# Weights paced by stage 0's heads, the last stage's FFN in two passes, ScalarE's table loaded early

## What was changed

Four things change. The weights: GpSimd issues the first QK part when the third token tile has landed, the first V half (now in two transfers) when all tokens of stage 0 are transposed, two more QK parts when the first pair's copies have landed, and the rest one at a time behind the masks of stage 0's heads 0 to 12. The order of chains: stage 0 projects Q and K of pair 4 ahead of the second V half, and stage 1's first V half ahead of its Q and K. The waits for the copies of K and Q have one semaphore per pair instead of two in turn. Behind the last stage, SC, the eight activations, FC and WO run in two passes over 256 tokens. ScalarE runs one exponential on one column before its first work.

```diff
@@ -60,12 +60,12 @@
         C[min(n, len(C) - 1)][5].extend(side)
 
     if i == 0:
-        for u in (1, 2, 3):
+        for u in (1, 2, 3, 4):
             for k in range(2):
                 chain("QK", 0, u, k)
         for t in range(4):
             chain("V", 0, t, 1)
-        for u in (4, 5, 6, 7):
+        for u in (5, 6, 7):
             for k in range(2):
                 chain("QK", 0, u, k)
         lead = len(C)
@@ -82,22 +82,32 @@
         for t in range(4):
             for r in range(2):
                 chain("OP", epi, t, r)
+    if i == 0:
+        for t in range(4):
+            chain("V", nx, t, 0)
     if has_n:
         for u in range(3):
             for k in range(2):
                 chain("QK", nx, u, k)
-    if has_n:
+    if has_n and has_e:
         for t in range(2):
             chain("V", nx, t, 0)
     sc = len(C)
-    if has_e:
+    if i == nst:
+        for g in range(2):
+            chain("SC", epi, g)
+            chain("FC", epi, g)
+            for t in (2 * g, 2 * g + 1):
+                for r in range(2):
+                    H.append(("WO", epi, t, r, len(C), []))
+    elif has_e:
         chain("SC", epi)
     if has_n:
-        for t in range(2, 4):
+        for t in range(2 if has_e else 4, 4):
             chain("V", nx, t, 0)
         for k in range(2):
             chain("QK", nx, 3, k)
-    if has_e:
+    if has_e and i < nst:
         chain("FC", epi)
         for t in range(4):
             for r in range(2):
@@ -135,6 +145,15 @@
             for h in range(2):
                 after(max(lead - 1, 0) + 2 * t + h if has_n else 0, ("XB", epi, t, h))
             after(op0 + 2 * t + 1, ("LS", epi, 1, t))
+    if i == nst:
+        for t in (1, 3):
+            after(op0 + 2 * t + 1, ("LR", epi, 1, t // 2))
+            for q in (t - 1, t):
+                after(op0 + 2 * t + 1, ("LN", epi, 1, q), ("T2", epi, q, 0))
+        for g in range(2):
+            for j in range(8):
+                after(sc + 2 * g, ("RE", epi, j, g))
+    elif has_e:
         after(op0 + 5, ("LR", epi, 1, 0))
         after(op0 + 6, ("LN", epi, 1, 0), ("T2", epi, 0, 0), ("LN", epi, 1, 1), ("T2", epi, 1, 0))
         after(min(op0 + 9, sc - 1), ("LR", epi, 1, 1))
...
-        s_s = s_xln[1][1][:, :].bitcast(F32)
+        s_s = [s_xln[1][1][:, :].bitcast(F32) for _ in range(nst - 1)] + [s_xln[0][1][:, :].bitcast(F32)]
...
+        s_warm = sb("s_warm", [128, 1], F32)
...
         xt_in = [sem(f"xlnT_from{k}") for k in range(2)]
         x2t_in = [sem(f"x2lnT_from{k}") for k in range(2)]
         ct_in = [sem(f"ct_from{k}") for k in range(2)]
-        q_in = [sem(f"q_from{k}") for k in range(2)]
-        k_in = [sem(f"k_from{k}") for k in range(2)]
+        q_in = [sem(f"q{u}_in") for u in range(NP)]
+        k_in = [sem(f"k{u}_in") for u in range(NP)]
         consts, init = sem("consts_in"), sem("init_done")
         ld_xl = [sem(f"xl{t}_in") for t in range(2)]
...
         ld_ow = [sem(f"ow{r}_in") for r in range(2)]
         ld_ffn, ld_row = sem("ffn_in"), sem("bias_rows_in")
         blk = st.enter_context(nc.Block())
+
+        def passes(i):
+
+            return 2 if i == nst - 1 else 1
+
+        def pass_tokens(i, g):
+            n = QB // passes(i)
+            return slice(g * n, (g + 1) * n)
+
+        def relus(i, g):
...
@@ -471,11 +505,11 @@
                         for hd in range(2):
                             for par in range(2):
                                 e.dma_start(dst[64 * par:64 * par + 64, :, hd, :],
-                                            src[64 * hd:64 * hd + 64, :, par, :]).then_inc(k_in[u % 2], 16)
+                                            src[64 * hd:64 * hd + 64, :, par, :]).then_inc(k_in[u], 16)
                     else:
                         c = slice(u * QB, (u + 1) * QB)
-                        e.dma_start(s_qx[0:64, c], s_q[64:128, c]).then_inc(q_in[u % 2], 16)
-                        e.dma_start(s_qx[64:128, c], s_q[0:64, c]).then_inc(q_in[u % 2], 16)
+                        e.dma_start(s_qx[0:64, c], s_q[64:128, c]).then_inc(q_in[u], 16)
+                        e.dma_start(s_qx[64:128, c], s_q[0:64, c]).then_inc(q_in[u], 16)
                 elif s.kind == "WO" and s.b == 1:
                     out_of_psum(w, ("WO", i, t, 0))
                     out_of_psum(w, ("WO", i, t, 1))
...
                 for c in range(s.c0, s.c1):
-                    mm = e.matmul(psF[f][0:rows, :], lhs(c), rhs(c), start=c == 0, stop=c == 7,
+                    mv = rhs(c)
+                    mm = e.matmul(psF[f][0:rows, 0:mv.shape[-1]], lhs(c), mv, start=c == 0, stop=c == 7,
                                   skip_group_check=True)
                     if c == 7:
...
                 if s.kind == "S":
                     _, h, k0, _, diag = rounds[a]
                     u, hd = divmod(h, 2)
-                    w.wait_ge(q_in[u % 2], 32 * (4 * i + u // 2 + 1))
-                    w.wait_ge(k_in[u % 2], 64 * (4 * i + u // 2 + 1))
+                    w.wait_ge(q_in[u], 32 * (i + 1))
...
                     if i == 0 and s.c0 == 0:
-                        w.wait_ge(ld_wv[b], 16)
+                        w.wait_ge(ld_wv[b], 32)
                     w.wait_ge(xt_in[a % 2], 32 * i + 16 * (a // 2 + 1))
                     chain(s, f, lambda c: s_xlnT[:, c * QB + a * 128:c * QB + (a + 1) * 128],
                           lambda c: s_wv[:, b * 4096 + c * 512:b * 4096 + (c + 1) * 512])
...
                           lambda c: s_ow[:, b * 4096 + c * 512:b * 4096 + (c + 1) * 512])
                 elif s.kind == "SC":
                     for k in range(2):
-                        w.wait_ge(x2t_in[k], 32 * (i + 1))
+                        w.wait_ge(x2t_in[k], 32 * i + (32 if passes(i) == 1 else 16 * (a + 1)))
                     w.wait_ge(ld_ffn, 48)
-                    ct = s_ct[i % 2]
-                    chain(s, f, lambda c: s_win[:, c * 128:(c + 1) * 128],
-                          lambda c: ct[:, c * QB:(c + 1) * QB])
+                    ct = s_ct[i % 2][:, :].rearrange("p (c t) -> p c t", c=8)[:, :, pass_tokens(i, a)]
+                    chain(s, f, lambda c: s_win[:, c * 128:(c + 1) * 128], lambda c: ct[:, c, :])
                 elif s.kind == "FC":
-                    w.wait_ge(relud, 8 * (i + 1))
-                    ct = s_ct[i % 2]
-                    chain(s, f, lambda c: s_fmat[:, c * 64:(c + 1) * 64],
-                          lambda c: ct[:, c * QB:(c + 1) * QB], rows=64)
+                    w.wait_ge(relud, relus(i, a))
+                    ct = s_ct[i % 2][:, :].rearrange("p (c t) -> p c t", c=8)[:, :, pass_tokens(i, a)]
+                    chain(s, f, lambda c: s_fmat[:, c * 64:(c + 1) * 64], lambda c: ct[:, c, :], rows=64)
                 elif s.kind == "WO":
-                    out_of_psum(w, ("FC", i, 0, 0))
+                    out_of_psum(w, ("FC", i, a * passes(i) // 4, 0))
                     e.matmul(psF[f], s_g[0:65, a * 128:(a + 1) * 128], s_wout[0:65, b * 512:(b + 1) * 512],
                              start=True, stop=True, skip_group_check=True).then_inc(full[f], 1)
                 elif s.kind == "BR":
-                    w.wait_ge(ld_ow[a], 16)
+                    w.wait_ge(ld_ow[a], 32)
                     w.wait_ge(ld_row, 32)
                     w.wait_ge(init, 1)
...
             act = on_act(s)
             if s.kind == "QK":
                 dst = s_kst[a % 2][:, :] if b else s_q[:, a * QB:(a + 1) * QB]
-                if b and 4 * i + a // 2:
-                    w.wait_ge(k_in[a % 2], 64 * (4 * i + a // 2))
+                if b and (i or a >= 2):
+                    w.wait_ge(k_in[(a - 2) % NP], 64 * (i if a < 2 else i + 1))
                 bias = s_bqk[:, a + 8 * b:a + 8 * b + 1]
                 w.wait_ge(consts, 16 * 6)
...
-                    e.tensor_scalar(s_s, psF[bank[key]], s_bin[:, 0:1], None,
+                    tk = pass_tokens(i, a)
+                    e.tensor_scalar(s_s[i][:, tk], psF[bank[key]][:, 0:tk.stop - tk.start], s_bin[:, 0:1], None,
                                     ALU.add).then_inc(free[bank[key]], 1)
...
-                    if i:
+                    if i and a == 0:
                         psum_ready(w, ("WO", i - 1, 3, 1))
                         psum_ready(w, ("WO", i - 1, 3, 0))
                     psum_ready(w, key)
-                    e.tensor_scalar(s_g[0:64, :], psF[bank[key]][0:64, :], s_b2[:, 0:1], None,
+                    tk = pass_tokens(i, a)
+                    e.tensor_scalar(s_g[0:64, tk], psF[bank[key]][0:64, 0:tk.stop - tk.start], s_b2[:, 0:1], None,
                                     ALU.add).then_inc(free[bank[key]], 1)
...
+            w.wait_ge(init, 1)
+            e.activation(s_warm[:, :], s_eps[:, 0:1], AF.Exp)
...
                 elif s.kind == "RE":
-                    out_of_psum(w, ("SC", i, 0, 0))
+                    out_of_psum(w, ("SC", i, b, 0))
                     w.wait_ge(consts, 16 * 6)
```

(67 more changed lines are left out.)

## The computation

```python
# attention, on layernorm(x)
qkv = encodings @ attn_w.T + attn_b
qkv = qkv.reshape(b, n, HEADS, 3 * HEAD).transpose(0, 2, 1, 3)
q, k, v = jnp.split(qkv, 3, axis=-1)
mask = jnp.arange(n)[:, None] <= jnp.arange(n)[None, :]
scores = jnp.einsum('bhki,bhqi->bhkq', k, q) / math.sqrt(HEAD)
probs = softmax(jnp.where(mask, scores, NEG_INF), axis=2)
combined = jnp.einsum('bhkq,bhkl->bhql', probs, v)
x = x + combined.transpose(0, 2, 1, 3).reshape(b, n, HIDDEN) @ out_w.T + out_b
# FFN, on layernorm(x): 64 channels, 16 units each
s = jnp.einsum('btd,dm->btm', x, Win) + bin_
h = relu(s[..., None] * W1 + b1)
g = jnp.einsum('btmh,mh->btm', h, W2) + b2
x = x + jnp.einsum('btm,md->btd', g, Wout) + bout
```

## Where the time went without the edit

| | before |
|---|---|
| median of 3 runs | 1924.74 us (1920.87 to 1927.96) |
| the profiled execution's own time | 1923.33 us |
| its span (slowest core) | 1921.8 us |
| TensorE matmuls busy | 1662.2 us, 86% |
| ScalarE busy | 1296.5 us, 67% |
| VectorE, GpSimd busy | 788.8 us, 41%; 488.6 us, 25% |
| all 8 weight loads of Q and K: issue to landing | 512 KB each, median 18.1 us |
| the two V loads, the two out projection loads | 1024 KB each, median 19.9 us and 39.4 us |

### Profiler output for the unedited kernel

How to read it: one execution, slowest core, us unless ns; L and a number is a source line. 1 busy time by engine, 2 the same in 40 slices (tenths; PEclk the granted TensorE clock), 3 DMA queues, 4 the chain that set the end, 5 groups by cost and what they waited for, 6 DMA issues and landing times.

```text
span 1921.8 us, 45323 instructions; the slowest of 8 cores (1911.6 to 1921.8 us)
## 1 busy us (share of the span) xinstructions
PE 1662.2 (86%) x15492; PEld 844.1 (44%) x15762; DVE 788.8 (41%) x1638; ACT 1296.5 (67%) x1729; POOL 488.6 (25%) x661
## 2 busy tenths in 40 slices
PE   2369999999899999999899999999898999987854
PEld 1134445444444445445444445445444445444421
DVE  3143434343374434344264534354255524431224
ACT  0126687787846688778845688778855678787951
POOL 1112413122142413113132423113123322213101
PEclk9689999999999999999999999999999999999977
DMA  8744544243174836154064725343245734331123
GB/s 168 124 85 112 122 121 107 49 134 78 38 173 92 170 86 143 41 124 102 21 163 97 182 62 167 54 117 93 38 125 119 165 78 137 77 89 45 19 67 105
DMA packets 331757, 196.53 MB, mean 102 GB/s; under 512 B 288975, under 2 KB 305359, under 8 KB 331024
## 3 DMA queue, kind: packets, MB, share of 16 engines
q1 hardware_dynamic: 326656, 184.64, 40.7%
q0 software_dynamic: 4080, 8.92, 2.9%
q10 hardware_dynamic: 800, 0.05, 0.0%
HBM read 85.00 MB, written 33.55 MB: 62 GB/s over the span
## 4 chain that ended last, share of the span: by engine, by line
PE 62%; issue 12%; ACT 9%; DVE 8%; DMA 3%; SPq 3%; POOL 2%; another core or an unknown queue 0%; DVEq 0%; ACTq 0%; POOLq 0%
PE psS L492 25%; PE psS L524 13%; PE psF L492 12%; PE psO L548 11%; ACT s_probs L726 7%; DVE s_xln L677 3%; DMA s_xr<-x 2%; ACT s_ct L739 2%; DVE s_st L663 2%; DVE s_xr L691 1%; SPq L473 1%; DVE s_combn L652 1%; DMA s_xlnT<-s_xln 1%; POOL s_xr L789 1%; PE psS L587 1%
## 5 line engine op out<-in xcount | busy, mean ns | idle before, releaser
L726 ACT ACTIVATE s_probs<-psS 128x1024 bf16<-128x1024 f32 (+2 forms) x1280 | 1071.4, 894 | 460.4 <-PE psS L524 456.1
L783 POOL TENSOR_TENSOR s_probs<-s_probs,s_tril 128x256 bf16<-128x256 bf16 x512 | 334.6, 674 | 1293.8 <-ACT s_probs L726 1293.7
L548 PEld LDWEIGHTS psO<-s_v,s_probs 128*128 128x128 bf16 x8704 | 348.9, 98 | 210.4 <-issue 78.0
L548 PE MATMUL psO<-s_v,s_probs 128*128 128x65 bf16 x8704 | 372.6, 194 | 44.2 <-DVE s_combn L652 22.5
L524 PE MATMUL psS<-s_q,s_k 64*128 64x512 bf16 (+3 forms) x1280 | 375.7, 352 | 39.2 <-ACT s_probs L726 21.1
L524 PE MATMUL psS<-s_qx,s_k 64*128 64x512 bf16 (+3 forms) x1280 | 375.7, 352 | 30.1 <-ACT s_probs L726 29.1
L492 PE MATMUL psS<-s_xlnT,s_wqk 128*128 128x512 bf16 x1163 | 304.8, 383 | 10.7 <-issue 6.8
L492 PE MATMUL psF<-s_xlnT,s_wqk 128*128 128x512 bf16 x754 | 202.2, 389 | 51.8 <-DMA s_xlnT<-s_xln 45.7
L492 PE MATMUL psS<-s_wv,s_xlnT 128*128 128x512 bf16 x810 | 206.4, 381 | 6.9 <-issue 6.3
L647 DVE RECIPROCAL s_rc<-psO 128x4 f32<-128x4 f32 x256 | 45.6, 178 | 338.9 <-PE psO L548 337.6
L492 PEld LDWEIGHTS psS<-s_xlnT,s_wqk 128*128 128x128 bf16 x1248 | 107.8, 98 | 163.0 <-issue 61.5
(11 more groups left out here) (63 smaller groups left out, 962.7 us busy)
## 6 DMA issues: line engine op xcount, KB each, us to landing
s_xr<-x SPq DMA_DIRECT2D x66, 512.0 KB, 5.8
out<-s_xr SPq DMA_DIRECT2D x64, 512.0 KB, 3.5
s_xl<-x SPq DMA_DIRECT2D x62, 512.0 KB, 4.9
s_qx<-s_q SPq DMA_DIRECT2D x256, 64.0 KB, 2.0
s_k<-s_kst SPq DMA_DIRECT2D x512, 32.0 KB, 1.9
s_wqk<-wqk_p POOLq DMA_DIRECT2D x8, 512.0 KB, 18.1
s_wv<-wv_r POOLq DMA_DIRECT2D x2, 1024.0 KB, 19.9
s_ow<-ow_r POOLq DMA_DIRECT2D x2, 1024.0 KB, 39.4
```

The costliest lines, as they stand in the source:

```text
L548: mm = e.matmul(psO[:, t * 65:(t + 1) * 65], P[:, o:o + 128], s_v[:, (kt * NH + h) * 65:(kt * NH + h + 1) * 65], start=first and j == 0 an ...
L726: e.activation(s_probs[(a % 2) * 2 + j][:, c0:c1], psS[:, o + c0:o + c1], AF.Exp, bias=0.0, scale=0.125).then_inc(expd, 1)
L783: e.tensor_tensor(dg, dg, tri, ALU.mult).then_inc(masked, 1)
```

## Forecast, written ahead of the run

The prediction took TensorE, busy 86% of the span, as the bound, with stage 0's idle time going straight to the end. It summed 37 - 5 + 4 + 5 = 41 us gained, so 1884 us, range 1870 to 1899.

## Timing with the edit

The kernel now needs 1.2% less time.

The changed kernel takes 1901.11 us (median of 4 runs, 1898.27 to 1901.91) against 1926.35 us for the kernel before, timed beside it; the ratio is 0.9878, with a 95% interval of 0.9859 to 0.9896. By the ratio that is 1.2% or some 23.5 us faster (the two medians lie 25.2 us apart), and 17 us slower than the 1884 us forecast.

The account below looks back on a forecast made before the run.

Parts of the forecast that it names:

- three waits that the weights made in stage 0: TensorE's waits before the first attention matmul at 84.50 us: 31.05, 17.12 and 15.34 us; the change was to clear all three.
- The first attention matmul 37 us sooner: Stage 0: first scores at 39 us instead of 60.82, then 8.3 us of work, so it starts at 47 instead of 84.50.
- the tokens' head start: Start of stage 0: tokens land some 8 us sooner without weight loads beside them; V weights issued later cost about 3 us.
- 5 us for weights that come late in stage 0: Stage 0: a loss of 5 us set against the 37 us gain, for weights that arrive late.
- its way to a slower kernel: Stage 0: paced weights still crowd the copies, three later pairs each wait 17.12 us, 51 against 41, ending at 1935 us; chance 0.03.
- 4 us at stage 1's first tokens: Stage 1's start: the 14.65 us wait shrinks by about 4 us, since two V chains need only half of the transposes.
- 5 us in the tail: Kernel's end: halved SC, activations and FC save some 6 us, four output matmuls fewer save 2, queueing costs about 3.
- the second pass queues behind the first, about 3 us: Last stage's tail: a cost of about 3 us on TensorE, set against the savings from two passes.
- The early table load, given 0: Kernel's start: the early table load hides behind the token loads and counts 0 in the sum.

## Looking back

### Why the prediction was right in direction and wrong in size

The main cause of the faster kernel is that in stage 0 neither GpSimd's masks nor the copies of K stand behind the loads of all the weights any more. With the pacing alone undone, all weights issued in a row behind the first pair's copies, the kernel took 0.9989 of the time before, so 21 of the 23.5 us are gone, and TensorE waited 34.92 us for the first mask. Most of it is the queue of GpSimd: it stood 22.60 and 15.55 us ahead of two small FFN loads (16.66 and 26.86 us in the kernel before), with its masks behind them. With the large weights still in a row, but the small FFN loads and bias rows issued late, the kernel took 0.9917, so some 14 us hang on the masks not waiting behind those loads. The rest is the pacing of the large weights, which leaves the transfer engines to the copies: 7.5 us by the ratios, whose intervals, 0.9859 to 0.9896 and 0.9895 to 0.9938, just touch, and 3.8 us by the mean spans of the cores.

The late FFN loads do not do it alone. In the kernel before, issuing them late brought only 0.9962, some 7 us, since TensorE then waited 17.27 us for the first pair's copies and 10.42 us for the second pair's. The step from there to 0.9917, some 9 us, has parts that no run separates: all later weights come behind the first pair's copies (the seventh attention matmul stands at 103.1 us instead of 110.1 in the mean over the cores), the new chain order shortens a wait in stage 1, and 1.4 us are the tail.

The prediction named three waits that the weights made in stage 0: 31.05 us for the first tokens, 17.12 us for the first pair's copies, 15.34 us for a mask. The last two did go, and that part of the mechanism held. The size was off by 17 us, and the range ended 2 us short. By the steps of the sum:

- *The first attention matmul 37 us sooner.* It came 30.5 us sooner (84.50 to 54.02). Two terms were mis-sized. The first chain started 4.5 us sooner, not 8: VectorE took up the last tokens 6.8 us sooner (15.63 instead of 22.42 us), but the first tokens' transposes ran beside the first weight load and took 7.37 us, where the last tokens' took 3.13. And the V half, which the change issues only after the transposes, was waited for 6.75 us, not 3. With these two loads issued at once at the start, as in the kernel before, the kernel took 0.9876 of the time before, the same as the whole change, and the first attention matmul came at 51.8 us against 52.2 in the mean over the cores: the 5 us net that the prediction gave to the tokens' head start was not there.
- *5 us for weights that come late in stage 0.* This step failed most. The trace shows 7.49, 2.73 and 2.93 us, 13.2 us together. The largest is no late weight but a wait for the second pair's K copies, which the sum had at nothing: the prediction counted such waits only in its way to a slower kernel, three of 17.12 us. Before, the mask wait of 15.34 us stood right ahead of them and hid them; with it gone they were the next to end last (10.42 us for them in the kernel before with the FFN loads late). Issuing the weights two heads earlier did away with the waits for weights and made that for the copies 13.62 us, at 0.9898 of the time before: what is won on one is lost on the other.
- *4 us at stage 1's first tokens.* 14.65 us became 9.47 us, 5.2 us. Right, and by the step named, the new chain order: over the cores this wait is 7.4 to 10.9 us in all six kernels that have the order, whatever their weights do, and 14.3 to 15.6 us in the two that do not. No run puts the old order back alone.
- *5 us in the tail.* The mean over the cores is 1.4 us, none on the two slowest cores. The halves save what was said: from the last SC to the end 15.7 us instead of 23.8. What failed is "the second pass queues behind the first, about 3 us": measured from the end of attention, its SC starts 38.8 us later instead of 32.0 in the mean, so 6.8 us (8.8 us on the slowest cores). Of these, 5.8 us lie between the end of the last tokens' layer norm and that SC, 9.7 us instead of 3.9. TensorE takes its chains in order, and FC of the first pass, which waits for eight activations, and four output matmuls stand ahead of the second SC. The eight activations over 256 tokens take 4.04 us, where 512 tokens take 5.74 us: 70%, not half. So two passes cost 8.1 us on ScalarE against 5.7, of which the first 4.04 us are in front of the second pass on TensorE. Part of the delay is VectorE's: it normalizes the second half's tokens before it takes the first pass's SC out of PSUM, which then has waited 2.2 us in the mean. No run changes that order.

The Trainium skill, on the page "ScalarE: Activation LUTs", section "Rules for kernel authors", gives an activation about 0.3 us plus 0.83 ns per element, which would be an estimate of 0.51 us for 256 elements and 0.73 us for 512. The traces agree as to the pace of eight in a row: 4.04 / 8 = 0.505 us and 5.74 / 8 = 0.718 us. One by itself reads 0.587 and 0.800 us there, as neighbours overlap.

The early table load, given 0, was not timed by itself, and neither was the semaphore per pair. In the trace of the kernel without the early load, ScalarE loads its table for 1.28 us right ahead of the first tokens' normalization (at 11.21 us on core 1), yet the first chain starts at 24.3 us in the mean over the cores, against 25.2 us with the early load: no gain shows. That the tail is 1.4 us shorter is read from the traces: 54.3 to 54.8 us in the mean over the cores in the five kernels with two passes, 55.8 to 56.0 in the three with one. The time of the kernel with one pass and without the early exponential (0.9897, interval 0.9867 to 0.9926) doesn't by itself separate it from 0 or from 5 us; without its one run of 1916.97 us, beside six from 1898.63 to 1899.97, it is 0.9885, 1.4 us from the whole change.

### What to carry to other kernels

An engine that both issues transfers and does work in the path of another should not have its work behind an issue that can stand: look for a gap ahead of an issue that waits for nothing visible, and move that load behind the work; here that was most of the gain. Before you count a removed wait as won, ask what was hidden behind it, and price that at the load the engines will then have: the copies behind the mask wait gave back 7.5 of 15.3 us. Splitting a serial tail in two helps only as far as no engine's order puts one pass in the way of the other and the instructions really shrink by half: here the last pass saved 8.1 us and 6.8 went back.

### What the runs showed of the hardware that was not expected

GpSimd took 15 transfers in a row (most of 512 KB) without a gap and then stood 22.60 and 15.55 us ahead of two small FFN loads (256 and 128 KB) while the transfer engines were full (mean busy share about 1.0 from 46 to 86 us). In the changed kernel, which issues them behind heads 11 and 12, it stands 0 and 1.82 us ahead of the same two loads. With them moved away, the same large loads in a row left it free for its masks at 47.60 us. Why the two loads stand, the profile does not show.

Copies from SBUF to SBUF that SyncE issues are slowed by weights that GpSimd issues: the K copies of 32 KB land in 1.9 us in the median of the whole kernel, and the last of the second pair's in 17.30 us with 6.5 MB of weights in the row. The Trainium skill says on the page "DMA: Bandwidth & Descriptors", section "Issuing engines are not separate DMA queues", that transfers of different issuing engines run on the same 16 transfer engines and interleave; the runs agree, with 1.9 us against 17.30. The wait for the second pair's copies grows with the weights issued beside them: 7.49 us as paced, 13.62 issued up to two heads earlier, 19.84 all in a row.
